# Reordered issue in the first and last stage of a two-layer kernel, with wider stores of queries and keys

### What does this kernel compute?

```python
x = x + L0_attn(layernorm(x))   # 16 heads; softmax(q1 k1' - lam * q2 k2') v, then W_proj
x = x + L0_ffn(layernorm(x))    # ternary weights, top-10% of 1024 hidden units
x = x + L1_attn(layernorm(x))   # linear attention, 32 heads of 64
x = x + L1_ffn(layernorm(x))    # routed block below

lam = exp(dot(lambda_q1, lambda_k1)) - exp(dot(lambda_q2, lambda_k2)) + LAMBDA_INIT

def L1_ffn(x):                       # xr: 2048 x 256
    route_probs = softmax(xr @ wr.T, axis=-1)          # 8 routes
    routes_k, indices_k = top_k(route_probs, 2)
    gates = routes_k / sum(routes_k, axis=-1, keepdims=True)
    h = silu(xr @ w1.T)
    h = silu(h @ w3.T)
    h = h @ w2.T
    out = zeros_like(xr)
    for k in range(2):
        out = out.at[indices_k[:, k]].add(gates[:, k:k + 1] * h)   # only rows 0 to 7 receive anything
    return out
```

### Which lines change?

In the first stage: on ScalarE the square root for the norm of chunk 0 and the high parts of the first two parts of the weights come ahead of the exponential for lambda, and the high part of the third comes after that of the transposed chunk 0. On TensorE, 19 unread products stand ahead of the lambda dots, 5 between them and the transposes, and 2 behind (before: 6, 16 and 4). VectorE copies the scale column `qs` ahead of the low weights of part 1. The stores of chunks 2 and 3 are two blocks of 128 rows wide, half as many and twice as large, and each waits only for its own half (high or low).

In the last stage: ScalarE does the first-layer SiLUs of chunks 0 and 1 ahead of the softmax exponential, and its warm-up exponential is gone; VectorE makes the low parts of chunks 0 and 1 ahead of the row maxima, that of chunk 2 ahead of the top-two places and that of chunk 3 behind the gates. TensorE adds up chunks 0 and 1 after the second layer of chunk 2, and chunks 2 and 3 at the end.

```diff
@@ -189,10 +189,9 @@
         dv, gp, w_hi_ok, w_lo_ok = st.sem("dv"), st.sem("gp"), st.sem("w_hi_ok"), st.sem("w_lo_ok")
         dots, exps, row_1, row_ok, col_ok, qs_ok = (
             st.sem(n) for n in ("dots", "exps", "row_1", "row_ok", "col_ok", "qs_ok"))
-        WARM = 16
         xn_ok, xt_ps, hi_ok, lo_ok = (st.sem(n) for n in ("xn_ok", "xt_ps", "hi_ok", "lo_ok"))
         qk_ps, qk_hi_ok, qk_lo_ok = (st.sem(n) for n in ("qk_ps", "qk_hi_ok", "qk_lo_ok"))
-        qk_out = scratch["qk_out"]
+        qk_out, stored = scratch["qk_out"], scratch["stored"]
         v_ps, v_ok, pad_ok = (st.sem(n) for n in ("v_ps", "v_ok", "pad_ok"))
         id_ok, stack_in = st.sem("id_ok"), st.sem("stack_in")
         HD2 = d.HD // 2
@@ -217,12 +216,14 @@
                             .then_inc(w_in, 16)
                 for c in range(d.NC):
                     b, t0 = c * d.CH // d.S, c * d.CH % d.S
-                    for j in range(NQ):
-                        sp.wait_ge(qk_lo_ok, NQ * c + j + 1)
-                        sp.wait_ge(qk_hi_ok, NQ * c + j + 1)
-                        for part, src in ((0, qk_hi), (1, qk_lo)):
-                            sp.dma_start(q_dram[part, b, P * j:P * (j + 1), t0:t0 + d.CH],
-                                         as_f32(src[:, c % 2, j, :])).then_inc(qk_out[c % 2], 16)
+                    wide = 1 if c < d.S // d.CH else 2
+                    for j in range(0, NQ, wide):
+                        for part, src, ok in ((0, qk_hi, qk_hi_ok), (1, qk_lo, qk_lo_ok)):
+                            sp.wait_ge(ok, NQ * c + j + wide)
+                            dst = q_dram[part, b, P * j:P * (j + wide), t0:t0 + d.CH]
+                            sp.dma_start(dst.rearrange("(j p) t -> p j t", p=P),
+                                         as_f32(src[:, c % 2, j:j + wide, :])).then_inc(qk_out[c % 2], 16)
+                            stored[c % 2] += 16
                     if c == d.S // d.CH - 1:
                         sp.wait_ge(pad_ok, 2)
                         for i in range(d.S // d.CH):
@@ -314,11 +315,11 @@
                 normal(0)
                 low_w(0)
                 low(0)
+                dve.wait_ge(col_ok, 1)
+                nc.vector.tensor_copy(qs[:, 0:1], ps_v[:, 0, 0, 0:1]).then_inc(qs_ok, 1)
                 low_w(1)
                 var(1)
                 low_w(2)
-                dve.wait_ge(col_ok, 1)
-                nc.vector.tensor_copy(qs[:, 0:1], ps_v[:, 0, 0, 0:1]).then_inc(qs_ok, 1)
                 for c in range(d.NC):
                     if c + 1 < d.NC:
                         if c:
@@ -351,13 +352,14 @@
                 for n, name in enumerate(("q1", "k1", "q2", "k2")):
                     nc.scalar.dma_start(lam_in[:, n, :], io["L0_attn_lambda_" + name].rearrange("(p k) -> p k", p=P))\
                         .then_inc(lam_s, 16)
+                norm_root(nc, act, w[0], 1)
+                act.wait_ge(w_in, 16)
+                high_w(0)
+                high_w(1)
                 act.wait_ge(dots, 1)
                 nc.scalar.activation(lam[0:1, 2:4], ps_v[0:1, 1, 1, 0:2], ACT.Exp).then_inc(exps, 1)
-                norm_root(nc, act, w[0], 1)
-                act.wait_ge(w_in, 16)
-                for part in range(3):
-                    high_w(part)
                 high(0)
+                high_w(2)
                 for c in range(d.NC):
                     if c + 1 < d.NC:
                         norm_root(nc, act, w[(c + 1) % 2], (c + 1) // 2 + 1)
@@ -409,19 +411,19 @@
                     ins.then_inc(v_ps, 1)
 
                 pe.wait_ge(id_ok, 1)
-                keep_busy(6)
+                keep_busy(19)
                 pe.wait_ge(lam_s, 64)
                 for n in range(2):
                     for k in range(d.KT):
                         ins = nc.tensor.matmul(ps_v[0:1, 1, 1, n:n + 1], lam_in[:, 2 * n, k:k + 1],
                                                lam_in[:, 2 * n + 1, k:k + 1], start=k == 0, stop=k == d.KT - 1)
                 ins.then_inc(dots, 1)
-                keep_busy(WARM)
+                keep_busy(5)
                 turn(0)
                 pe.wait_ge(row_ok, 1)
                 nc.tensor.matmul(ps_v[:, 0, 0, 0:1], row[0:1, :], one[0:1, 0:1], start=True, stop=True)\
                     .then_inc(col_ok, 1)
-                keep_busy(4)
+                keep_busy(2)
                 for c in range(d.NC):
                     for j in range(NQ):
                         if c >= 1:
@@ -579,7 +581,7 @@
                     load_stack(d, keep, scratch, g, sp, load[g % RING])
 
                 for i in range(2):
-                    sp.wait_ge(scratch["qk_out"][i], 16 * (2 * d.E // P) * d.NC)
+                    sp.wait_ge(scratch["qk_out"][i], scratch["stored"][i])
                 for i, name in enumerate(("W_syn", "W_out")):
                     sp.dma_start(w_raw[:, i, :].rearrange("p (a n) -> p a n", n=d.E if i == 0 else d.N),
                                  io["L0_ffn_" + name].rearrange("(a p) n -> p a n", p=P)).then_inc(wt_in[i], 16)
@@ -2331,16 +2333,16 @@
                 dve.wait_ge(iota_ok, 1)
                 nc.vector.tensor_copy(iota_f[:], iota_i[:])
                 last_low()
+                low_h(0)
+                low_h(1)
                 dve.wait_ge(l_ps, d.NC)
                 link(nc.vector.tensor_reduce(lmax[:], ps_l[:], AX.X, ALU.max))
                 nc.vector.tensor_tensor(lg[:], ps_l[:], spread(lmax[:], NE), ALU.subtract).then_inc(lmax_ok, 1)
                 shares()
-                low_h(0)
+                low_h(2)
                 places()
-                low_h(1)
                 gates()
-                for c in range(2, d.NC):
-                    low_h(c)
+                low_h(3)
                 dve.wait_ge(a_ps, 1)
                 nc.vector.tensor_copy(acc[:], ps_a[0:NE, 0:d.E]).then_inc(acc_ok, 1)
                 dve.wait_ge(a_ps, 2)
@@ -2355,9 +2357,6 @@
                 for k in range(d.KT):
                     act.wait_ge(t_ps, k + 1)
                     nc.scalar.activation(turned_rows(d, keep, 0, k, LAST * d.CH, d.CH), ps_2[:, k, :], ACT.Copy).then_inc(hi_ok, 1)
-                nc.scalar.activation(warm[:], w.sd[:, 0:1], ACT.Exp, scale=0.0).then_inc(warm_ok, 1)
-                act.wait_ge(lmax_ok, 1)
-                nc.scalar.activation(ex[:], lg[:], ACT.Exp).then_inc(ex_ok, 1)
 
                 def layer1(c):
                     for m in range(d.KT):
@@ -2377,10 +2376,15 @@
                             .then_inc(h2_ok, 1)
 
                 layer1(0)
-                for c in range(d.NC):
-                    if c + 1 < d.NC:
-                        layer1(c + 1)
-                    layer2(c)
+                layer1(1)
+                act.wait_ge(lmax_ok, 1)
+                nc.scalar.activation(ex[:], lg[:], ACT.Exp).then_inc(ex_ok, 1)
+                layer2(0)
+                layer1(2)
+                layer2(1)
+                layer1(3)
+                layer2(2)
+                layer2(3)
 
             @block.tensor
             def _(pe):
@@ -2464,9 +2468,11 @@
                     if 2 <= c + 1 < d.NC:
                         layer1(c + 1)
                     layer2(c)
-                    if c:
-                        add_up(c - 1)
-                add_up(d.NC - 1)
+                    if c == d.NC - 2:
+                        for i in range(c):
+                            add_up(i)
+                for c in (d.NC - 2, d.NC - 1):
+                    add_up(c)
                 pe.wait_ge(acc_ok, 1)
                 for k in range(d.KT):
                     ins = nc.tensor.transpose(flat_l[:, k * NE:(k + 1) * NE], acc[:, k * P:(k + 1) * P],
@@ -2502,6 +2508,7 @@
             scratch = {
 
                 "qk": nc.dram_tensor("qk_parts", [2, d.B, 2 * d.E, d.S], F32).ap(),
+                "stored": [0, 0],
                 "qk_out": [att.enter_context(nc.semaphore(f"qk_out{i}")) for i in range(2)],
             }
             keep["tern"] = att.enter_context(nc.sbuf_tensor("ternary", [P, 2, d.KT * d.N], mybir.dt.bfloat16))
```

### What does the profiler show before the change?

How to read it: one execution, slowest core, us unless ns; L and a number is a source line. 1 busy time by engine, 2 the same in 40 slices (tenths; PEclk the granted TensorE clock), 3 DMA queues, 4 the chain that set the end, 5 groups by cost and what they waited for, 6 DMA issues and landing times. The chain is left out here.

```text
span 1211.0 us, 18514 instructions
## 1 busy us (share of the span) xinstructions
PE 1093.7 (90%) x7094; PEld 757.6 (63%) x7094; DVE 904.9 (75%) x1697; ACT 621.9 (51%) x1091; POOL 215.8 (18%) x176
## 2 busy tenths in 40 slices
PE   8889999999999988787767989999996999999978
PEld 7723333333333436676656768888885889898866
DVE  6688999999999634589888986555554878897832
ACT  3327788787887764776631233333334333433323
POOL 1306300000000002000034221000002644744300
PEclk9969999999999999888988999999998999999989
DMA  4863033033120000000000021011001000000010
GB/s 154 250 154 53 3 54 54 11 45 54 26 31 2 2 1 31 1 1 1 18 1 1 1 92 35 18 36 35 18 1 61 1 1 1 1 1 1 1 66 5
DMA packets 25418, 40.02 MB, mean 33 GB/s; under 512 B 3688, under 2 KB 12912, under 8 KB 25328
## 3 DMA queue, kind: packets, MB, share of 16 engines
q1 hardware_dynamic: 24752, 38.82, 13.3%
q10 hardware_dynamic: 576, 0.00, 0.0%
HBM read 28.06 MB, written 10.49 MB: 32 GB/s over the span
## 5 line engine op out<-in xcount | busy, mean ns | idle before, releaser
L769 DVE TENSOR_REDUCE att_mx<-att_ps_m 128x2 f32<-128x1024 f32 x256 | 310.9, 1225 | 24.6 <-PE att_ps_m L635 21.0
L746 ACT ACTIVATE att_prob<-att_ps_s 128x512 f32<-128x512 f32 x512 | 278.2, 596 | 89.6 <-PE att_ps_s L685 77.7
L701 PE MATMUL att_ps_o<-att_prob,v_rows 128*32 128x256 f32 (+1 forms) x1920 | 159.3, 405 | 0.0
L1979 POOL TENSOR_TENSOR qry_prod<-qry_qr,lin_ksum 128x512 f32<-128x512 f32 x64 | 92.9, 1452 | 303.0 <-ACT qry_qr L2100 288.9
L685 PE MATMUL att_ps_s<-qst,kst 50*128 50x512 f32 x512 | 128.0, 496 | 11.0 <-ACT att_prob L746 10.4
L685 PEld LDWEIGHTS att_ps_s<-qst,kst 50*128 50x128 f32 x512 | 48.1, 183 | 123.7 <-ACT att_prob L746 114.2
L635 PE MATMUL att_ps_m<-kst,qst 48*128 48x512 f32 x512 | 109.9, 424 | 10.0 <-DVE att_mx L769 7.2
L2100 ACT ACTIVATE qry_qr<-qry_ps_q 128x512 f32<-128x512 f32 x64 | 38.3, 598 | 132.9 <-PE qry_ps_q L153 124.0
L153 PE MATMUL qry_ps_o<-qry_m,qry_n_hi 128*128 128x256 f32 x512 | 99.2, 292 | 0.6 <-DVE qry_n_lo L2009 0.5
L701 PEld LDWEIGHTS att_ps_o<-att_prob,v_rows 128*32 128x32 f32 x1920 | 38.1, 108 | 84.6 <-ACT att_prob L746 71.1
L1690 DVE SCALAR_TENSOR_TENSOR key_k_lo<-kf_ps,key_k_hi 128x512 fp32r<-128x512 f32 x64 | 44.2, 691 | 61.6 <-ACT key_k_hi L1768 61.0
(11 more groups left out here) (427 smaller groups left out, 2330.7 us busy)
## 6 DMA issues: line engine op xcount, KB each, us to landing
qst<-qk_parts SPq DMA_DIRECT2D x48, 128.0 KB, 4.5
kst<-qk_parts SPq DMA_DIRECT2D x48, 128.0 KB, 6.4
qk_parts<-att_out SPq DMA_DIRECT2D x16, 256.0 KB, 4.8
qk_parts<-qk_lo SPq DMA_DIRECT2D x16, 256.0 KB, 5.0
residual<-L_attn_x SPq DMA_DIRECT2D x4, 512.0 KB, 7.5
lin_wq_raw<-L_attn_Wv SPq DMA_DIRECT2D x4, 512.0 KB, 3.7
lin_wq_raw<-L_attn_Wq SPq DMA_DIRECT2D x4, 512.0 KB, 5.8
lin_wq_raw<-L_attn_Wo SPq DMA_DIRECT2D x4, 512.0 KB, 3.8
```

The source lines that it names most:

```text
L701: ins = nc.tensor.matmul(ps_o[32 * h:32 * h + 32, cols], vall[:, NS * b + s, h0 + h, :], prob[:, u % PR, h, cols], start=s == 0, stop=s == ...
L746: nc.scalar.activation(prob[:, u % PR, 2 * j + r, :], ps_s[:, (n + r) % BANKS, :], ACT.Exp).then_inc(exp_ok, 1)
L769: nc.vector.reduce_max(mx[:, v % 2, :, m], ps_m[:, n % 2], AX.X).then_inc(m_rd, 1)
L1979: nc.gpsimd.tensor_tensor(prod[:, u % 2, :], qr[:, u % 2, :], ksum[:, b, cols(n)], ALU.mult).then_inc(pr_ok, 1)
```

### What were the times without the change?

| | before |
|---|---|
| median of 3 runs | 1212.49 us |
| the profiled execution's own time | 1212.83 us |
| its span in the trace | 1211.0 us |
| TensorE matmuls busy | 1093.7 us (90%) |
| VectorE busy | 904.9 us (75%) |
| ScalarE busy | 621.9 us (51%) |
| mean granted TensorE clock | 0.958 |
| first stage in the trace | 0 to about 55 us |
| last stage in the trace | about 1153 us to the end |

### Did it help?

The kernel now needs 0.8% less time.

The changed kernel takes 1203.33 us, the median of 4 runs (1202.48 to 1203.86), against 1212.82 us beside it (4 runs, 1210.98 to 1215.29). The ratio is 0.992, with a 95% interval of 0.9901 to 0.9939: about 9.5 us faster. The forecast was 1202.2 us.

The account below looks back on a forecast made before the run. The prediction took waits in the first and last stages to hold up TensorE, which otherwise works without a gap. Its terms, 5.5 + 1.3 + 3.5 = 10.3 us, gave 1202.2 us, range 1198.5 to 1206.

Parts of the forecast that it names:

- a wait in the last stage: Last stage: with SiLUs and low parts before 1174 us, chunk 0's second layer follows the routing products at once: 5.5 us.
- 3.5 for the first stage: First stage: TensorE's work and everything behind it moves up about 3 us; with the shorter store queue, 3.5 us together.
- second term: Last stage, chunk 0's 24 second-layer products: 5.49 us against a later chunk's 2.80; half of those 2.7 us counted, 1.3.
- The rest of the last stage: Behind chunk 0's second layer: TensorE stays busy; gates, some 2 us later, are needed only after chunk 2's second layer.
- the store queue: End of the first stage: half as many store issues take the queue off that end, some 0.9 us at most.
- The step that was too small: First stage: with the root first, normed rows come about 3.2 us sooner, TensorE is free about as early; about 3 us.
- The rival: Last stage and attention's loads: late softmax makes TensorE wait in every chunk, larger stores delay loads; 1217 us; slower: chance 0.02.

Follow-up runs that it names:

- all, once more: The changed kernel itself, same program, run again beside the one with the filled gap: 1202.29 us, ratio 0.9905.
- narrow stores: The changed kernel, but with the stores of chunks 2 and 3 one block wide, each still waiting only for its own half: 1202.79 us, ratio 0.99.

### Why was the prediction right?

The forecast was a gain of 10.3 us, to 1202.2 us: 5.5 for a wait in the last stage, 1.3 for quicker products behind it, 3.5 for the first stage. Measured were 9.5 us between the medians (1212.82 and 1203.33 us, ratio 0.992, 0.9901 to 0.9939), and 11.1 us in a second comparison (1213.36 and 1202.29 us, ratio 0.9905). In the first pair of profiles 5.5 us were gained up to attention's start, 2.6 lost in the middle stages and 6.5 gained in the last: 9.3 together. The last stage went as forecast; that the total came out so near owes something to luck, because in the rest an underestimate and a loss that nobody forecast offset each other.

**The main cause of the gain is the wait that left the last stage.** TensorE had ended the routing products at 1173.85 us and waited until 1179.32 for the second layer of chunk 0, while ScalarE did the exponential (1174.52), loaded the SiLU table (1.28 us) and only then began SiLUs whose inputs had all been complete by 1166.7 us. ScalarE before the change (start, us, operation, output<-input, idle before):

```profile
1174.52 0.31 ACT L2360 ACTIVATE rt_ex<-rt_lg 128x128 f32<-128x128 f32 x1 [4.16 <-DVE rt_lg L2336]
1174.85 1.28 ACT L2368 ACT_TABLE_LOAD   x1
1176.14 0.60 ACT L2368 ACTIVATE rt_h<-rt_ps_th 128x512 f32<-128x512 f32 x1
```

and after it:

```profile
1167.32 0.60 ACT L2367 ACTIVATE rt_h<-rt_ps_th 128x512 f32<-128x512 f32 x1
...
1172.03 1.28 ACT L2381 ACT_TABLE_LOAD   x1
1173.32 0.31 ACT L2381 ACTIVATE rt_ex<-rt_lg 128x128 f32<-128x128 f32 x1
1173.65 1.28 ACT L2375 ACT_TABLE_LOAD   x1
```

With eight ScalarE operations (four SiLUs and the four copies to high parts) ahead of the exponential, the second layer starts at once (1170.95 us, right behind the routing products that end there). The stage went from 57.6 to 51.1 us, and with the last stage changed alone the kernel took 1206.54 us against 1214.27, which is 7.3 us by the ratio of 0.994. The prediction had 5.5 us for the wait, which is what left (5.47). Of the other 1.0 us of the stage, 0.7 is the next term, and 0.3 came off the work behind it.

**Its second term, half of a lost 2.7 us, was mis-sized by half.** The 24 second-layer products of chunk 0 had taken 5.49 us, a later chunk's 2.80, and were to get 1.3 us quicker because TensorE no longer stands still so long. They took 4.85 us instead of 5.49. In a second profile they took 4.52, but there the clock fell earlier and the routing products ahead of them took 4.42 instead of 4.06. Both groups together took 9.60 us before and 8.91 to 8.94 in five profiles with the new last stage, so the term is worth 0.7 us. The granted clock had fallen to half already under the routing products (0.67 on average over them) and was 0.57 over the second layer, against 0.51 before. With the gap of nearly 2 us ahead of the last routing products, in which TensorE waits for its input, filled with unread products, the clock stayed full over them, and fell after them: the second layer took 4.6 us, and the kernel 1202.52 us against 1202.29. What hides in this stretch isn't won by that filling.

The page "TensorE: Matmul & The Clock Gate" of the Trainium skill says in its Part 1 that the array's clock is either full or half and is granted by recent activity; the rows agree as to the two levels (pairs of one product take 1.12 or 2.07 us).

**The rest of the last stage was forecast rightly.** The forecast let TensorE stay busy behind that term, with the gates some 2 us later in the stage. The softmax with two table changes takes ScalarE's place between 1172.03 and 1174.93 us, where TensorE is busy with chunk 0, and the gates are ready at 1185.0 us, 2.9 us later in the stage than before. They are first needed at 1186.89. From 1166.89 us to the end of the sums (1197.0) TensorE never waits. A little more may be left: ScalarE starts on the SiLUs of chunk 0 only at 1167.32 us. Before the copies of the last turned rows, which stand ahead of them, it was idle for 12.96 us, though by the order of TensorE's queue the inputs of those SiLUs were complete near 1157. Taking them first was not run.

A table load takes 1.28 us in this trace, and 1.3 pass from the end of one function to the start of the next. The page "ScalarE: Activation LUTs" of the Trainium skill, section "What ACT_TABLE_LOAD costs", has the same 1283 ns for the load but adds a drain of 1380 ns, which this trace does not show. By the measurement the new order had 1.3 us per change to hide, not 2.7.

**The first stage: a sum that came out by luck, from two errors that offset each other.** The forecast was 3.5 us: 3 from the work moving up and the rest from the store queue, which was to leave the end of the stage (at most 0.9). In fact the work moved up by 4.3 us (the transposes of chunk 0 from 14.84 to 10.50 us, ScalarE's end from 54.07 to 49.74), the store queue gave its 0.9, and attention's first maximum came 5.5 us earlier. The step that was too small took its size from the square root, 3.2 us sooner. The root did that: the normed rows were ready at 9.87 us instead of 12.86, 3.0 sooner. But TensorE had come to them another 2.0 us later, and now comes 0.6 us behind them. What set the transposes was TensorE's own queue: it stood still for 3.9 us until the lambda vectors landed, and only then ran 16 unread products. In the new order 19 of them fill that wait and 5 follow. With the root ahead but the products as before, the transposes were back at 14.71 us and the kernel took 1205.42 us, 7.5 us by the ratio, about what the last stage gives alone. So nothing to be measured came of the root alone. The products alone would be worth 1 to 2 of the 4.3 us, as an estimate: with the root behind the exponential the normed rows were ready only at 12.9 us, and the dots that the exponential waits for come 0.6 us later in the new order. That was not run.

**But attention gave some of it back, and that was not forecast.** The forecast had everything behind the first stage move up with it. Of the 5.5 us at attention's first maximum, 4.3 were left at its first exponential and 2.8 at the start of the last stage. With the first stage changed alone the kernel gained 4.1 us by the ratio of 0.9966 (medians 1209.86 against 1214.27; interval 2.8 to 5.5 us), which is nearer to the forecast 3.5 than the 5.5 at attention's start. In that start TensorE is at half clock for a long stretch, and how much work falls into it decides its length:

| kernel | first maximum | to the first exponential | PEclk over it | from there to the last stage |
|---|---|---|---|---|
| before | 56.65 us | 32.39 us | 0.63 | 1064.4 us |
| last stage alone | 57.26 us | 32.17 us | 0.63 | 1064.2 us |
| all but the unread products | 55.40 us | 32.70 us | 0.63 | 1064.9 us |
| first stage alone | 51.25 us | 32.46 us | 0.63 | 1064.9 us |
| all | 51.19 us | 33.59 us | 0.59 | 1065.8 us |
| all, once more | 51.28 us | 34.73 us | 0.61 | 1064.2 us |
| all, gap filled | 50.88 us | 33.55 us | 0.59 | 1066.0 us |
| all, narrow stores | 52.00 us | 34.74 us | 0.56 | 1064.2 us |

All eight run the same instructions between these marks. The four short ones (32.2 to 32.7 us) are those in which the clock came back sooner in the work; in the others a further one or two pairs of products ran at 2.07 us instead of 1.12. Three executions began at practically the same time (51.19 to 51.28 us) and took 32.5, 33.6 and 34.7 us, so no cost of the change itself is fixed here. That four of the five early starts were among the long ones suggests that starting earlier tends to cost 1 to 2 us in that place, and 1 to 3 us over both columns together (1098.9 to 1099.6 us against 1096.4 to 1097.6 in the four short ones). Why the clock returns later in the work then stays open, and eight profiles don't settle it. The last column by itself spreads by 1.9 us with no order by start. Such shifts are a likely reason why single times of one program lay 1 to 5 us apart (1207.22 to 1212.43 with the first stage alone), and the terms can be summed only to a microsecond or two.

The page "TensorE: Matmul & The Clock Gate" of the Trainium skill says in its Part 1 that the activity window isn't in step with the kernel, so that one kernel shows different numbers of slow products from run to run. The three profiles that start alike agree with the different numbers; the reason for them no run here shows.

**The rival did not come.** It had the softmax, behind eight ScalarE operations and a second table change, make TensorE wait in every chunk, and the larger stores delay attention's loads: 1217 us. TensorE never waits there, as said. The loads for attention start at 34.05 us instead of 39.04, and with narrow stores the kernel took 1202.79 us, the same within what is measured.

### What carries over to other kernels?

When one engine runs several short chains, look for what its queue does between an input that is ready and its first use: here SiLUs whose inputs were ready waited over 9 us behind an exponential whose result TensorE needed only 16 us later, and putting first what the critical engine waits for was worth 6 to 7 of the 10 us. Unread products, if they are wanted to keep the clock up (no run here leaves them out), belong in front of a wait for a transfer, where they cost nothing as long as they end before it, and not behind it, where they can delay the first real product (all together by 4.2 us here). A gain early in a kernel is not the gain at its end: read it again at the later marks, in more than one execution, before it is put down to the change.

### What did the runs show of the hardware?

- The same instructions from attention's first maximum to the last stage took between 1096.4 and 1099.6 us in eight profiles. Where the granted clock stepped between half and full within the work differed even between two executions of one program (34.73 against 33.59 us in attention's start).
- In the last stage the clock fell only some time behind a short standstill: TensorE was busy for 0.43 of the 2.00 us up to 1166.90 us, and the clock was full over them and 0.67 over the next four. Filling the standstill moved the fall to behind the routing products and left the kernel's time as it was. That the standstill brings the fall on is likely from this, not shown: a second one, of 0.77 us, stood ahead of the later fall.
- An unread product of `ident` took 0.39 us on average in the first 9 us of the changed kernel (19 in 7.46 us; 19 in 6.30 with the first stage alone) and 0.28 after it (5 in 1.38 us), while PEclk is 1.00 over the first 17 us of the kernel before, where 16 of them took 6.35 us: in that start the view's clock doesn't tell how fast the products run.
- A table load does not wait for what its function waits for: in the changed kernel ScalarE loaded the table for the first square root at 2.65 us, and the root ran at 7.24, after 3.31 us of waiting for its input. A load ahead of such a wait cost nothing.
- Stores of 512 KB took 0.42 to 1.34 us each to issue, against 0.37 to 0.51 for those of 256 KB. Half as many issues were therefore only a little less queue time: the 8 took 5.8 us in sum, the 16 before 7.1.
